# Expert layers and third self-attention of a perceiver: weight transfers issued a few per block, gating moved into the block of the experts

### Which function is being tuned?

```python
def _L2_attn_ref(x, W_qkv, b_qkv, W_out, b_out):      # the third self-attention: 4 heads of 64
    q, k, v = jnp.split(x @ W_qkv + b_qkv, 3, axis=-1)
    ...
    scores = jnp.einsum('bhqd,bhkd->bhqk', q, k) / jnp.sqrt(jnp.float32(HDIM))
    weights = jax.nn.softmax(jnp.where(causal[None, None], scores, -jnp.inf), axis=-1)
    ...
    return out @ W_out + b_out

def _L1_ffn_ref(hidden_states, gate_w, w1, w2, w3):   # 8 experts, hidden width 896
    scores = x @ gate_w.T
    mult, idx = _route(scores)      # top 2; weight of each from the scores within 2% of it
    g = (jax.nn.one_hot(idx, E, dtype=x.dtype) * mult[..., None]).sum(axis=1)
    h1 = jnp.einsum('th,efh->tef', x, w1)
    h3 = jnp.einsum('th,efh->tef', x, w3)
    y = jnp.einsum('tef,ehf->th', jax.nn.silu(h1) * h3 * g[:, :, None], w2)

def _L3_ffn_ref(x, gate_w, gate_b, w1, b1, w2, b2):   # 8 experts, hidden width 1024
    scores, idx = jax.lax.top_k(xf @ gate_w + gate_b, 2)
    g = jax.nn.softmax(scores, axis=-1)
    Wte = jnp.zeros((T, E)).at[jnp.arange(T)[:, None], idx].add(g)
    for each expert e:
        h = jax.nn.gelu(xf @ w1e + b1e, approximate=False)
        acc = acc + Wte[:, e] * (h @ w2e + b2e)
```

### What does the change do?

The norm block of the two expert layers issues the first expert's transfers only; the other two experts and the next layer's area are issued by SyncE in the block of the experts. The gating is written as a class whose parts run in that same block: TensorE computes the scores ahead of the first expert's products, VectorE and ScalarE make the gates meanwhile (with operations over both token tiles at once), and in layer 3 TensorE turns the gates behind the first expert's wide products and makes the bias products behind the second expert's narrow ones. The narrow products use two psum banks instead of four. In the third self-attention the twelve transfers wait in a list: the norm block issues four, each following block of products two, and the attention block the rest, with the next layer's area behind the last.

```diff
@@ new class Trickle
+class Trickle:
+    def __init__(self, core):
+        self.core, self.waiting, self.behind = core, [], None
+    def add(self, landed, pairs):
+        self.waiting += [(landed, dst, src) for dst, src in pairs]
+    def issue(self, sp, most):
+        for landed, dst, src in self.waiting[:most]:
+            sp.dma_start(dst, src).then_inc(*landed.step(16))
+        del self.waiting[:most]
+        if not self.waiting and self.behind is not None:
+            self.behind.issue(sp)
+            self.behind = None
@@ products()
     with core.block() as block:
+        if core.trickle.waiting:
+            @block.sync
+            def _(sp):
+                core.trickle.issue(sp, 2)
@@ layer_norm()
-def layer_norm(core, *starting):
+def layer_norm(core, *starting, ahead=True):
...
                 for loading in starting:
                     loading.issue(sp)
-                if core.ahead is not None:
+                core.trickle.issue(sp, 4)
+                if ahead and core.ahead is not None:
                     core.ahead.loading.issue(sp)
@@ attend()
+            @block.sync
+            def _(sp):
+                core.trickle.issue(sp, len(core.trickle.waiting))
@@ layer2_attention()
-        layer_norm(core, loading, core.early[1])
+        core.early[1].trickle()
+        core.trickle.behind = core.ahead.loading
+        layer_norm(core, loading, ahead=False)
@@ class ExpertWeights
-    def issue(self, sp):
+    def issue(self, sp, first=0, most=None):
+        for e in range(first, self.buffers if most is None else most):
+            self.fetch(sp, e)
+
+    def trickle(self):
         for e in range(self.buffers):
-            self.fetch(sp, e)
+            self.core.trickle.add(self.landed[e], [(dst[:, e, :, :], kxn(src[e])) for dst, src in self.pairs])
@@ new class FirstExpert
+class FirstExpert:
+    def __init__(self, weights):
+        self.weights = weights
+    def issue(self, sp):
+        self.weights.fetch(sp, 0)
@@ experts()
-def experts(core, gate, weights, func, b1s=None):
+def experts(core, gating, weights, func, b1s=None):
     nc, xnT = core.nc, core.xnT
...
     HB = 4
     HID = 2
     gated = weights.gated is not None
+    gate = gating.gate
     up, acted, hid, down, added = (core.counter(x) for x in ("up", "acted", "hidden", "down", "added"))
     with core.scratch() as sb:
         h = sb("h", [P, HID, FT, T])
...
         with core.block() as block:
             @block.sync
             def _(sp):
+                weights.issue(sp, 1)
+                if core.ahead is not None:
+                    core.ahead.loading.issue(sp)
                 for e in range(BUF, E):
                     sp.wait_ge(*down.reached(TT * (e - BUF + 1)))
                     weights.fetch(sp, e)
...
                     pe.wait_ge(*hid.reached((e + 1) * FT))
                     for t in range(TT):
                         i = e * TT + t
-                        if i >= 4:
-                            pe.wait_ge(*added.reached(i - 3))
-                        bank = core.bank[4 + i % 4]
+                        if i >= 2:
+                            pe.wait_ge(*added.reached(i - 1))
+                        bank = core.bank[4 + i % 2]
                         for f in range(FT):
                             last = nc.tensor.matmul(bank[:, 0:D], h[:, e % HID, f, t * P:(t + 1) * P],
                                                     weights.down[:, e % BUF, f, :], start=f == 0,
                                                     stop=f == FT - 1)
                         last.then_inc(*down.step())
+                gating.scores(pe)
                 for e in range(E + 1):
                     if e < E:
                         widen(e)
+                    if e == 0:
+                        gating.turn_gates(pe)
                     if e >= 1:
                         narrow(e - 1)
+                    if e == 2:
+                        gating.bias_products(pe)
             @block.scalar
             def _(act):
+                gating.exponential(act)
                 for e in range(E):
                     if e >= HID:
                         act.wait_ge(*down.reached(TT * (e - HID + 1)))
...
             @block.vector
             def _(dve):
+                chain = Chain(dve, core.counter("dve_chain"))
                 def add(e):
                     for t in range(TT):
                         i = e * TT + t
                         dve.wait_ge(*down.reached(i + 1))
                         if i >= TT:
                             dve.wait_ge(*added.reached(i - TT + 1))
-                        nc.vector.scalar_tensor_tensor(out=core.x[:, t, :], in0=core.bank[4 + i % 4][:, 0:D],
+                        nc.vector.scalar_tensor_tensor(out=core.x[:, t, :], in0=core.bank[4 + i % 2][:, 0:D],
                                                        scalar=gate[:, t, e:e + 1], in1=core.x[:, t, :],
                                                        op0=ALU.mult, op1=ALU.add).then_inc(*added.step())
+                gating.choose(dve, chain)
+                gating.weigh(dve, chain)
                 for e in range(E + 1):
                     if e < E and gated:
                         if e >= HID:
...
                                                     ALU.mult).then_inc(*hid.step())
                     if e >= 1:
                         add(e - 1)
...
@@ new classes Gating, NearGating, SoftGating
+class Gating:
+    BANK = 6
+    def __init__(self, core, sb, w, bias=None):
+        self.core, self.w, self.bias = core, w, bias
+        self.scored, self.ready, self.exped = core.counter("gate_scored"), core.counter("gate_ready"), core.counter("gate_exped")
+        self.s, self.left, self.gate, self.more = (sb(x, [P, TT, E]) for x in ("s", "left", "gate", "more"))
+        self.hot, self.v, self.first = sb("hot", [P, 2, TT, E]), sb("v", [P, 2, TT]), sb("first", [P, TT])
+        self.order = sb("order", [P, E])
+    def scores(self, pe):
+        nc, core = self.core.nc, self.core
+        for t in range(TT):
+            out = core.bank[self.BANK][:, t * E:(t + 1) * E]
+            for k in range(DT):
+                last = nc.tensor.matmul(out, core.xnT[:, k, t * P:(t + 1) * P], self.w[:, k, :], start=k == 0,
+                                        stop=k == DT - 1 and self.bias is None)
+            if self.bias is not None:
+                last = nc.tensor.matmul(out, core.one_row, self.bias[:], start=False, stop=True)
+        last.then_inc(*self.scored.step())
+    def wide(self, x):
+        return x.unsqueeze(2).to_broadcast([P, TT, E])
+    def top_two(self, dve, chain):
+        nc, s, left, v, first = self.core.nc, self.s, self.left, self.v, self.first
+        order = self.order[:].unsqueeze(1).to_broadcast([P, TT, E])
+        for e in range(E):
+            last = nc.vector.memset(self.order[:, e:e + 1], float(E - e))
+        chain(last)
+        dve.wait_ge(*self.scored.reached(1))
+        chain(nc.vector.tensor_copy(s[:].rearrange("p t e -> p (t e)"), self.core.bank[self.BANK][:, 0:TT * E]))
+        for j, src in enumerate((s, left)):
+            hot = self.hot[:, j, :, :]
+            chain(nc.vector.tensor_reduce(v[:, j, :], src[:], AX.X, ALU.max))
+            chain(nc.vector.tensor_tensor(hot, src[:], self.wide(v[:, j, :]), ALU.is_equal))
+            chain(nc.vector.tensor_tensor(hot, hot, order, ALU.mult))
+            chain(nc.vector.tensor_reduce(first[:], hot, AX.X, ALU.max))
+            chain(nc.vector.tensor_tensor(hot, hot, self.wide(first[:]), ALU.is_equal))
+            if j == 0:
+                chain(nc.vector.scalar_tensor_tensor(out=left[:], in0=hot, scalar=LOWEST, in1=s[:], op0=ALU.mult, op1=ALU.add))
+    def turn_gates(self, pe):
+        pass
+    def bias_products(self, pe):
+        pass
+    def add_bias(self, dve, chain):
+        pass
+    def gates(self, chain, share):
+        nc = self.core.nc
+        chain(nc.vector.tensor_tensor(self.gate[:], self.hot[:, 0, :, :], self.wide(share[:, 0, :]), ALU.mult))
+        chain(nc.vector.tensor_tensor(self.more[:], self.hot[:, 1, :, :], self.wide(share[:, 1, :]), ALU.mult))
+        return nc.vector.tensor_tensor(self.gate[:], self.gate[:], self.more[:], ALU.add)
+class NearGating(Gating):
+    def __init__(self, core, sb, w):
+        super().__init__(core, sb, w)
+        self.dist, self.lim, self.near, self.e = (sb(x, [P, 2, TT, E]) for x in ("dist", "lim", "near", "e"))
+        self.size, self.share = sb("size", [P, TT, E]), sb("share", [P, 2, TT])
+    def choose(self, dve, chain):
+        nc = self.core.nc
+        self.top_two(dve, chain)
+        dist, lim, near, size = self.dist, self.lim, self.near, self.size
+        chain(nc.vector.scalar_tensor_tensor(out=size[:], in0=self.s[:], scalar=-1.0, in1=self.s[:], op0=ALU.mult, op1=ALU.max))
+        for j in range(2):
```

(97 more changed lines are left out.)

### What does the profiler show before the change?

One profiled execution on the slowest core, in us unless ns is written; L12 is line 12 of the kernel. 1 busy time (PEld: TensorE's weight loads), 2 busy tenths in 40 slices (PEclk: granted clock), 3 DMA queues, 4 the chain that ended last, 5 costly groups with the idle time before them and its releaser, 6 DMA issues. The chain is left out here.

```text
span 2252.6 us, 31446 instructions
## 1 busy us (share of the span) xinstructions
PE 1726.4 (77%) x11498; PEld 1072.0 (48%) x11528; DVE 1331.6 (59%) x3315; ACT 967.0 (43%) x1499; POOL 389.1 (17%) x245
## 2 busy tenths in 40 slices
PE   4648998947469995479986999357958898856499
PEld 3434554536335554368853555224624444434288
DVE  3948882558578843232256884152589999947400
ACT  1423666414416672011141667121517887834132
POOL 2661000003440000000005000000026556510000
PEclk9869999778789995589988999679969999977599
DMA  4164310001472201324149120512341122000332
GB/s 126 50 144 80 57 29 13 7 22 29 127 132 45 42 1 48 123 75 160 62 133 152 33 54 1 215 34 90 116 78 37 36 44 43 15 3 1 113 112 80
DMA packets 97451, 155.50 MB, mean 69 GB/s; under 512 B 19573, under 2 KB 80840, under 8 KB 90763
## 3 DMA queue, kind: packets, MB, share of 16 engines
q1 hardware_dynamic: 96523, 150.28, 26.2%
q10 hardware_dynamic: 768, 3.15, 0.9%
HBM read 126.39 MB, written 27.00 MB: 68 GB/s over the span
## 5 line engine op out<-in xcount | busy, mean ns | idle before, releaser
L1507 PE MATMUL psum<-area,ctxT 128*128 128x256 f32 x512 | 146.7, 426 | 41.6 <-PEq L97 40.8
L2252 PE MATMUL psum<-I-15882qs,I-15887ks 99*128 99x256 bf16 x872 | 133.8, 276 | 32.2 <-ACT I-15900pT L2346 27.0
L2346 ACT ACTIVATE I-15900pT<-psum 128x1024 f32<-128x1024 f32 x128 | 127.4, 1023 | 58.5 <-PE psum L2277 53.8
L1685 ACT ACTIVATE I-6101pT<-psum 128x1024 f32<-128x1024 f32 x128 | 124.1, 1021 | 58.3 <-PE psum L1627 58.0
L1685 ACT ACTIVATE I-1118pT<-psum 128x1024 f32<-128x1024 f32 x128 | 124.1, 1021 | 57.4 <-PE psum L1627 57.0
L1685 ACT ACTIVATE I-11446pT<-psum 128x1024 f32<-128x1024 f32 x128 | 124.1, 1021 | 55.3 <-PE psum L1627 55.0
L1507 PEld LDWEIGHTS psum<-area,ctxT 128*128 128x128 f32 x512 | 109.4, 217 | 77.9 <-issue 58.0
L1710 DVE TENSOR_REDUCE I-6102pm<-psum 128x1 f32<-128x512 f32 x192 | 119.7, 683 | 17.3 <-PE psum L1604 17.3
L1710 DVE TENSOR_REDUCE I-1119pm<-psum 128x1 f32<-128x512 f32 x192 | 119.7, 683 | 16.0 <-PE psum L1604 15.9
L1710 DVE TENSOR_REDUCE I-11447pm<-psum 128x1 f32<-128x512 f32 x192 | 119.6, 683 | 14.5 <-PE psum L1604 14.4
L2252 PEld LDWEIGHTS psum<-I-15882qs,I-15887ks 99*128 99x128 bf16 x872 | 76.0, 98 | 100.0 <-ACT I-15900pT L2346 55.6
(11 more groups left out here) (656 smaller groups left out, 3737.6 us busy)
## 6 DMA issues: line engine op xcount, KB each, us to landing
I-14438up_w<-in_L_ffn_w SPq DMA_DIRECT2D x8, 1024.0 KB, 11.0
I-14439down_w<-in_L_ffn_w SPq DMA_DIRECT2D x8, 1024.0 KB, 11.2
I-28568up_w<-in_L_ffn_w SPq DMA_DIRECT2D x8, 1024.0 KB, 5.1
I-28569down_w<-in_L_ffn_w SPq DMA_DIRECT2D x8, 1024.0 KB, 7.7
I-9909up_w<-in_L_ffn_w1T SPq DMA_DIRECT2D x8, 896.0 KB, 4.7
I-9910gated_w<-in_L_ffn_w3T SPq DMA_DIRECT2D x8, 896.0 KB, 7.4
I-9911down_w<-in_L_ffn_w2T SPq DMA_DIRECT2D x8, 896.0 KB, 9.4
key_parts<-I-256part SPq DMA_DIRECT2D x48, 128.0 KB
```

Source lines behind the costliest of these rows:

```text
L1507: last = nc.tensor.matmul(bank[:, 0:D], self.core.ctxT[:, k, i * P:(i + 1) * P], self.w[:, k, :], start=k == 0, stop=k == DT - 1)
L1685: nc.scalar.activation(pT[:, i % HELD, :].rearrange("p (a b) -> p a b", b=BANK), core.psum[:, 2 * (i % 2):2 * (i % 2) + 2, :], ACT.Exp, sc ...
L2252: last = nc.tensor.matmul(pair(j)[:, k // 2, (k % 2) * T:(k % 2 + 1) * T], ks[:, h % KEYS, (4 * i + k) * P:(4 * i + k + 1) * P], qs[:, h, ...
L2346: nc.scalar.activation(halves(pT[:, j % HELD, :]), pair(j), ACT.Exp, scale=scale).then_inc(*weighed.step())
```

### How long did it take before?

| | |
|---|---|
| time, median of 3 | 2254.6 us (2247.55 to 2257.39) |
| profiled execution | 2254.4 us, span 2252.6 us |
| mean granted TensorE clock | 0.867 |
| PE / DVE / ACT busy | 77% / 59% / 43% |
| DMA | 155.50 MB, mean 69 GB/s |
| experts' weights of layer 1, 896 KB each, issue to landing | 4.7 (up), 7.4 (gated), 9.4 us (down) |
| experts' weights of layer 3, 1024 KB each | 5.1 (up), 7.7 us (down) |
| experts' weights loaded in self-attention 2 | 11.0 (up), 11.2 us (down) |
| products of experts, layer 1 | 974.7 us to about 1115 us |
| products of experts, layer 3 | 2136.9 us to the end |

### Faster or slower?

Faster: a run takes 3.0% less time than it did.

The kernel after takes 2186.59 us (median, 2180.71 to 2191.18), the kernel before 2251.99 us beside it (2247.55 to 2257.39): a ratio of 0.970, 95% interval 0.968 to 0.9719. It is 65.4 us faster. The profiled execution has a span of 2186.1 us and a mean granted TensorE clock of 0.877, against 0.867.

The account below looks back on a forecast made before the run. The expert loops were taken as bound by TensorE (about 140 and 115 us), with weights arriving faster than used. 26 + 23 + 12 = 61 us off 2254.6 gave about 2194; predicted 2195 us, range 2183 to 2210.

Parts of the forecast that it names:

- 26 us in expert layer 1: Expert layer 1: scores no longer wait for SyncE's issues nor products for the gating; first product from 974.7 to about 948.5.
- 23 us in the third self-attention: Third self-attention: spreading the transfers regains TensorE's 25.91 us idle, except some 2 us of waiting for small tables.
- 12 us in expert layer 3: Expert layer 3: first product from 2136.90 to near 2121, less work moved into the experts' block; 12 us gained.
- the first expert's third transfer would be what it waits for: Expert layer 1: third transfer, issued at 938.98, lands 9.4 us later at 948.4; first product at about 948.5.
- the attention end just after the last issue: Third self-attention: attention needs about 14 us and would end near 1463, just after SyncE's last issue at 1460.94.
- some 2 us of waiting for the small tables behind the weights: Third self-attention: the only part of the wait not gained, some 2 us, leaving 23 us.
- the term for what moves into the block: Expert layer 3: turning the gates and bias products (2.6 us) join the experts' block; two table loads delay GELU a little.
- strongest way to a slower kernel: Expert layers: later requests arrive behind the products; 4 us new waiting at each of 16 experts, about 2258 us; slower 0.02.

### Why was the prediction right?

The prediction was 2195 us with a range of 2183 to 2210 and 0.95 for faster; the kernel takes 2186.6 us, 65.4 us less than before. The forecast was a sum of 26 us in expert layer 1, 23 us in the third self-attention and 12 us in expert layer 3. The traces show 27.1, 21.2 and 14.3 us.

**The main cause.** SyncE's stalled DMA issues no longer hold a block open. Before, TensorE idled 19.18 us ahead of the scores of expert layer 1, 25.91 us ahead of the queries of the third self-attention and 5.17 us ahead of the scores of expert layer 3; after, 0.70 us each. With only the attention's transfers spread, the kernel took 2229.4 us against 2253.3 us and the attention's stage 36.6 us in place of 60.4. With only the expert layers' transfers split it took 2229.5 us, and their stages were 22.6 us shorter. With the attention's twelve transfers issued all in its attention block, the stage took 54.0 us, 14.8 us more than in the kernel after, and TensorE stood 16.88 us at that block's end. The gating inside the block of the experts, alone, took the kernel to 2228.2 us, with the two expert stages 23.9 us shorter. Alone the transfers are thus worth 46.4 us of stage time (23.8 and 22.6) and the gating 23.9, against 62.6 together: of the gain about two thirds are the transfers' and about one third the gating's.

**Why the issues stall.** In the kernel before the first four transfers of 1 MB are issued in 0.5 to 1 us each, and from there on a pair takes 5.1 us. The timeline before, from the fourth transfer of the third self-attention:

```profile
1434.49 1.00 SPq L732 DMA_DIRECT2D I-14439down_w<-in_L_ffn_w  x1
1435.53 4.54 SPq L732 DMA_DIRECT2D I-14438up_w<-in_L_ffn_w  x1
1440.12 0.59 SPq L732 DMA_DIRECT2D I-14439down_w<-in_L_ffn_w  x1
1440.75 4.34 SPq L732 DMA_DIRECT2D I-14438up_w<-in_L_ffn_w  x1
1445.13 0.70 SPq L732 DMA_DIRECT2D I-14439down_w<-in_L_ffn_w  x1
1445.88 4.08 SPq L732 DMA_DIRECT2D I-14438up_w<-in_L_ffn_w  x1
...
1456.40 4.50 SPq L117 DMA_DIRECT2D area<-in_L_ffn_gate_wT  x1
```

From 1440.75 to 1445.88 that is 2.1 MB in 5.1 us, about 410 GB/s, and over the attention block after the trace shows 402 GB/s with its DMA engines fully busy: the issues go at the rate at which the queue drains. Even the table of 8 KB behind the weights takes 4.50 us to issue. In expert layer 1 before, with 896 KB each, the seventh transfer is the first that takes over 4 us (4.61). Whether the queue is full by bytes, by transfers or by something else was not tried. What holds the block is the issue and not the landing: before, the queries start 0.4 us after the last issue ends, while the weights still come in. The window from there (us of the window, busy us and instructions of PE, PEld, DVE, ACT and POOL, granted clock, DMA share, GB/s):

```profile
1461.70:1469.20 7.50, 6.56 (x16) 5.00 (x16) 1.99 (x4) 0.95 (x2) 0.00 (x0) 0.59 0.68 243
```

The Trainium skill, in "DMA: Bandwidth & Descriptors", section "Where 436 GB/s comes from", states a fabric ceiling of 435 GB/s and about 358 GB/s on the HBM side as the one that binds for loads. The trace, with one core loading, is above the lower figure and under the ceiling, and the measurement decides.

**Expert layer 1: 26 forecast, 27.1 measured.** The first product moved from 36.6 us after the layer's first issue to 9.7 us, where 10.4 had been forecast. The step that the first expert's third transfer would be what it waits for held: TensorE waits 3.44 us for it. It landed 8.7 us after its issue, where the forecast had taken 9.4 us, the median before. The gating was done 2.6 us after the first product began and TensorE never waited for it; its operations over both token tiles took 0.17 to 0.19 us each, where those over one tile had taken 0.17 to 0.25. The transfers alone are worth 17.9 us here, the gating alone 13.1 us, and both together 27.1: 3.4 of the missing 3.9 us are that wait for the weights.

**Third self-attention: 23 forecast, 21.2 measured.** The forecast had the attention end just after the last issue, so that the issues would cost nothing more. That held but for 1.3 us: the attention's last copy ends at 1433.5, the last issue, behind the 8 KB table that takes 5.66 us, only at 1434.7, and TensorE stands 2.12 us in place of 0.79 at the block's end. The step "some 2 us of waiting for the small tables behind the weights" failed in this kernel: the next norm starts 0.7 us after the last addition. What came in its place was the clock. The output product and the rest of its block took 7.5 us in place of 4.7 because the granted clock was 0.50 there, against 1.00 before. 25.2 us less 1.3 and 2.8 us is 21.1. The slower block also covered the wait for the tables. With the attention's transfers spread alone the output product ran at 0.95, and there SyncE waited 0.8 us for the last table and the next norm started 1.46 us after the last addition. That kernel's trace, the window of the output product's block and the next norm's first instruction:

```profile
1463.00:1468.90 5.90, 3.41 (x12) 1.94 (x12) 1.10 (x4) 0.25 (x1) 0.00 (x0) 0.95 0.63 216
...
1468.69 0.75 DVE L241 BATCH_NORM_STATS2 I-14855stats<-x 128x6 f32<-128x256 f32 x2 [1.46 <-PEq L98]
```

So the wait was there, at 0.8 us and not 2, and in the kernel after it was hidden by chance. The stage of that kernel was 2.6 us shorter than in the kernel after: 1.9 us behind the attention block, and 0.8 us in the products of the queries and keys (5.79 us in place of 6.54). The stretch at the lower clock fell there into the attention block (0.78), which SyncE's issues hold as long anyway.

**Expert layer 3: 12 forecast, 14.3 measured.** The first product came 16.2 us sooner in its stage, as forecast (16), but the term for what moves into the block was too large: 4 us forecast, 1.8 us measured (115.0 us from the first product to the store, 113.2 before). The 4 us were sized by what the turning of the gates and the bias products took before (2.6 us) and by two table loads. The bias products, 2.04 us at the lower clock in a block of their own, take 1.13 us among the experts' products, at full clock, and the turning 0.38 us in place of 0.59. The table loads cost TensorE nothing: the exponential and GELU's load end at 2072.3, 3.7 us after the first product, and the first expert's products run on without a gap meanwhile. The Trainium skill, in "ScalarE: Activation LUTs", section "What ACT_TABLE_LOAD costs", gives 1283 ns for a load plus about 1380 ns of drain, 2.66 us for every switch. The trace agrees with the load (1.28 us) and shows no drain beside it here: GELU starts 1.31 us after the exponential ends.

**No new waits.** The forecast's strongest way to a slower kernel was that TensorE would wait 4 us at each of the 16 experts for weights requested later. Only the first of each layer waited for its weights, 3.44 and 0.57 us. From the first product to the next layer, expert layer 1 took 148.8 us, against 148.9.

**Beyond the sum.** The forecast started from 2254.6 us and took 61 us off; the kernel came out 7.0 us below that sum. 2.6 us of it are the starting point, as the kernel before has a median of 2251.99 us beside the kernel after, and 1.6 us are the terms (62.6 us in place of 61). The remaining 3 us or so are not the change's mechanism: the untouched last self-attention took 90.3 us against 93.5, at a mean clock of 0.75 against 0.70. That the terms' own errors (+1.1, -1.8 and +2.3 us) nearly cancel is luck.

### What carries over to other kernels?

Where engines meet at block ends, a queue that only issues transfers is one of them: put no more into a block than it can issue while the block computes, first what the next block needs, and let the rest be issued inside long blocks. Moving the lump to another block saves only what that block can hide. With all twelve transfers in the attention block the stage took 54.0 us, against 60.4 before and 39.2 spread, and TensorE stood 16.88 us at the block's end. A short chain of small operations between two stages is hidden by starting the next stage's products ahead of it, and the gains of two such changes do not add up where the next wait, here the landing of the first weights, comes in between.

### What did the runs show of the hardware?

The same products, in the same order, ran at a granted clock of 1.00 or 0.50 of 2.4 GHz depending on where the stretch at the lower level fell. The windows of both kernels over the attention block and the output product behind it (us of the window, busy us and instructions of each engine, granted clock, DMA share, GB/s), before:

```profile
1473.70:1487.60 13.90, 9.48 (x48) 5.02 (x48) 10.35 (x34) 8.39 (x25) 0.00 (x0) 1.00 0.00 0
1487.60:1492.40 4.80, 3.41 (x12) 1.94 (x12) 0.85 (x2) 0.00 (x0) 0.00 (x0) 1.00 0.00 0
```

and after:

```profile
1419.80:1434.90 15.10, 9.48 (x48) 5.02 (x48) 10.35 (x34) 8.39 (x25) 0.00 (x0) 0.98 1.06 402
1434.90:1442.60 7.70, 6.34 (x12) 3.34 (x12) 0.85 (x2) 0.00 (x0) 0.00 (x0) 0.50 0.43 145
```

The 12 matrix products of the second line are busy 3.41 us at 1.00 and 6.34 us at 0.50. Ahead of the fall TensorE had been busy 63% of the attention block (9.48 of 15.10 us) and stood idle for 2.12 us; in the kernel before it had been busy 68% of it (9.48 of 13.90 us) and stood idle for 0.79 us, and the clock stayed at 1.00. With all twelve transfers issued in the attention block TensorE stood idle for 16.88 us, and the same 12 products again took 6.34 us at 0.50. The attention itself, with the weights coming in at 402 GB/s beside it, is no slower than without (TensorE 9.48 us busy in both, VectorE 10.35, ScalarE 8.39): this traffic did not slow the engines here.

In the last self-attention, which both kernels have alike, the timeline shows the value products before:

```profile
2055.20 3.49 PE L254 MATMUL psum<-area,I-27366yT 128*128 128x256 f32 x8 [2.72 <-PEq L97]
```

and after:

```profile
2005.88 1.97 PE L280 MATMUL psum<-area,I-27293yT 128*128 128x256 f32 x8 [3.17 <-PEq L98]
```

Over this whole stage TensorE is busy 51.1 us before and 47.6 us after, for the same 254 products. Over the six traces the stages that no run changes, apart from the first, differ by 1.6 to 4.1 us, as much as the errors of the single terms of the sum. For the other stages that this is the clock was not shown. What decides where the lower stretch falls was not tried.
